# Local value product with tokens on partitions, a column of ones for the softmax sum, split first loads and new instruction orders

### What is the reference?

```python
def local_attention(q, k, v):            # 8 heads of 64, windows of 64 tokens
    ...
    sim = jnp.einsum('bhwid,bhwjd->bhwij', bq, bk)   # own window and the one before
    sim = jnp.where(mask, -jnp.finfo(sim.dtype).max, sim)
    attn = jax.nn.softmax(sim, axis=-1)
    out = jnp.einsum('bhwij,bhwjd->bhwid', attn, bv)
    return out.reshape(b, h, n, d)

def _layer(x, wqkv, qs, ksc, wo, lg, lb, w1, b1, w2, b2):
    h = shift_token(x)
    q, k, v = jnp.split(h @ wqkv, 3, axis=-1)
    ...                                   # heads, l2norm, scales, rotary
    o = local_attention(q, k, v)
    x = x + o.transpose(0, 2, 1, 3).reshape(b, n, INNER) @ wo
    h = layernorm(shift_token(x)) * lg + lb
    a, g = jnp.split(h @ w1 + b1, 2, axis=-1)
    return x + (a * jax.nn.gelu(g, approximate=False)) @ w2 + b2

x = _layernorm(x + attn_ref(x, ...))      # the search layer
x = _layernorm(x + ffn_ref(x, ...))       # _layer twice
```

### Which lines change?

The probabilities are turned undivided. The value product now has tokens on partitions and 65 columns: v carries a column of ones, so its last column is the softmax sum. VectorE takes the reciprocal of that column and multiplies 128x256 values on the way out of PSUM (o_norm), four turns on TensorE (oT) put features on partitions again, and one 128x512 copy (o_f) replaces two of 128x256. The accumulator of the exponentials is no longer asked for. The identity, the columns, and Wq and Wk get a semaphore each; the last moves to another queue, and ScalarE's table-loading exponential is put ahead of its own two loads. The rotary tables are loaded straight into both layers' buffers and scaled by tile (8 steps instead of one of 8 instructions). The counts of idle matmuls differ (29 ahead of the first turn instead of none, 15 in the early search instead of none; 12 at the very start as before), and all orders are new.

```diff
-        x_turn.1+23@0 x_turn.0@1 proj.0+3@0 proj.1@1 spread.0.0+9@0 spread.0.1@1 spread.1.0@2 spread.1.1@3 max.0.0@01
+        x_turn.0+29@0 x_turn.1+2@1 proj.0+3@0 proj.1@1 spread.1.0+10@0 spread.0.0@1 spread.1.1@2 spread.3.1@3 spread.3.0@4
+        max.1.0@01 spread.2.0@5 max.3.0@23 spread.2.1@4 spread.0.1@5 max.2.0+1@23 max.0.0@45 max.2.1@01 max.3.1+4@23 v_proj@6
...
-        load_first x_feat.1 x_feat.0 hi.0 hi.1 mid.0 mid.1 ...
+        warm load_cols load_ident x_feat.0 x_feat.1 hi.0 hi.1 mid.0 mid.1 ...
...
-                pe.wait_ge(*upto("load_first"))
+                pe.wait_ge(*upto("load_ident"))
                 for name in orders["PE"]:
                     kind, *ix = name
-                    if name != orders["PE"][0]:
-                        warm(p.heat[name])
+                    warm(p.heat[name])
...
                     elif kind == "pT":
                         l, j, r = ix
-                        pe.wait_ge(*upto("wnorm", l, j, r))
+                        pe.wait_ge(*upto("wexp", l, j, r))
...
                     elif kind == "o":
-                        l, j, w = ix
+                        l, j, r = ix
+                        pe.wait_ge(*upto("p_feat", l, j, r))
+                        pe.wait_ge(*upto("v_nat", l, j))
+                        for k in range(max(j - 1, 0), j + 1):
+                            pe.wait_ge(*upto("v_mix", l, k))
+                        for c in range(PAIRS):
+                            for w in range(2):
+                                m = mm(z[64 * w:64 * w + 64, c * (DH + 1):(c + 1) * (DH + 1)],
+                                       p_t[:, j % 2, r * PAIRS + c, 64 * w:64 * w + 64], (v_nat if w else v_mix)[:, j % 2, 2 * c + r, :])
+                    elif kind == "oT":
+                        l, j = ix
                         for r in range(2):
-                            pe.wait_ge(*upto("p_feat", l, j, r))
-                        for values in [("v_nat", l, j)] if w else [("v_mix", l, k) for k in range(max(j - 1, 0), j + 1)]:
-                            pe.wait_ge(*upto(*values))
+                            pe.wait_ge(*upto("o_norm", l, j, r))
                         for c in range(PAIRS):
-                            for r in range(2):
-                                m = mm(z[64 * r:64 * r + 64, c * 64:(c + 1) * 64], (v_nat if w else v_mix)[:, j % 2, 2 * c + r, :],
-                                       p_t[:, j % 2, r * PAIRS + c, 64 * w:64 * w + 64])
+                            m = turn(z[:, c * P:(c + 1) * P], o_n[:, j % 2, c, :, :].rearrange("p r d -> p (r d)"))
...
-                            m = A(wexp[:, k, :], z[:, c * P:(c + 1) * P], ACT.Exp, bias=wm[:, j % 2, k:k + 1],
-                                  accum_out=wsum[:, j % 2, k:k + 1])
+                            m = A(wexp[:, k, :], z[:, c * P:(c + 1) * P], ACT.Exp, bias=wm[:, j % 2, k:k + 1])
...
-                        m = A(o_f[:, j % 2, :, 64 * w:64 * w + 64],
-                              bank("o", l, j, w)[:, 0:PAIRS * 64].rearrange("p (c q) -> p c q", c=PAIRS), ACT.Copy)
+                        m = A(o_f[:, j % 2, :, :], bank("oT", l, j).rearrange("p (c q) -> p c q", c=PAIRS), ACT.Copy)
...
                     elif kind == "tables":
+                        l, j = ix
                         dve.wait_ge(*upto("load_layers", 0))
-                        for l in range(LAYERS):
-                            for c in range(4):
-                                m = TT(rot[l][:, c, :, :], tab[:, c, :, :],
-                                       scl[:, l, c, :].unsqueeze(1).broadcast_to([P, T, DH]), ALU.mult)
+                        if l:
+                            dve.wait_ge(*upto("load_layers", LOADS - 1))
+                        x = rot[l][:, :, j, :]
+                        m = TT(x, x, scl[:, :].rearrange("p (l c d) -> p l c d", l=LAYERS, c=4)[:, l], ALU.mult)
...
-                    elif kind == "wnorm":
+                    elif kind == "o_norm":
                         l, j, r = ix
                         here = slice(r * PAIRS, (r + 1) * PAIRS)
-                        dve.wait_ge(*upto("wexp", l, j, r))
-                        dve.reciprocal(wsum[:, j % 2, here], wsum[:, j % 2, here]).then_inc(sem(name), 1)
+                        dve.wait_ge(*upto("o", l, j, r))
+                        z = bank("o", l, j, r)[:, 0:PAIRS * (DH + 1)].rearrange("p (c d) -> p c d", c=PAIRS)
+                        dve.reciprocal(wsum[:, j % 2, here], z[:, :, DH]).then_inc(sem(name), 1)
                         dve.wait_ge(*upto(*name, short=1))
-                        x = wexp[:, here, :]
-                        m = TT(x, x, wsum[:, j % 2, here].unsqueeze(2).broadcast_to([P, PAIRS, P]), ALU.mult)
+                        m = TT(o_n[:, j % 2, :, r, :], z[:, :, 0:DH], wsum[:, j % 2, here].unsqueeze(2).broadcast_to([P, PAIRS, DH]),
+                               ALU.mult)
```

More of the change, by code:

```diff
@@ L74 @@
[L74 to L82, removed]
@@ new lines @@
+        max.6.1@45 pv.0.1@0 gturn.0.2@1 st.3.1@67 max.1.3@45 max.0.3@23 pv.2.1@0 gturn.3.1@6 gturn.1.2@7 out_back@4 pv.1.1@5
+        st.4.1@01 max.2.3@23 pv.3.1@6 st.6.1@45 max.5.2@01 st.5.1@23 pv.4.1@6 pv.6.1@4 st.7.1@01 max.7.2@23 max.6.2@67
+        att_turn.0@5 pv.5.1@4 st.1.2@01 wf.0@5 gturn.2.2@4 st.0.2@23 max.5.3@67 pv.7.1@5 st.2.2@01 max.4.3@23 pv.1.2@6
+        n2_turn.0@7 st.4.2@45 max.7.3@01 gturn.0.3@6 m1.0.0@7 m1.0.1@2 pv.2.2@3 st.5.2@01 gturn.1.3@7 m2.0@2 gturn.3.2@4
+        pv.4.2@5 pv.0.2@6 st.3.2@01 max.6.3@45 st.7.2@23 pv.5.2@6 pv.3.2@0 gturn.3.3@1 att_turn.1@7 h_turn.0.0@6 st.6.2@45
@@ new lines @@
+        st.0.3@23 gturn.2.3@0 wf.1@7 qk.0.0.1@6 qk.0.0.0@7 pv.7.2@4 st.2.3@23 pv.6.2@5 pv.0.3@6 st.3.3@45 st.1.3@23 n2_turn.1@0
+        pv.2.3@1 pv.3.3@4 st.6.3@67 m1.1.1@0 m1.1.0@5 pv.1.3@2 st.4.3@67 st.5.3@45 pv.6.3@3 pv.4.3@0 st.7.3@67 att_turn.2@1
+        m2.1@4 qkT.0.0.1@5 wf.2@1 pv.5.3@4 pv.7.3@2 h_turn.0.1@3 qkT.0.0.0@4 n2_turn.2@5 v.0.0@2 m1.2.1@3 m1.2.0@5 s.0.0@67
+        qk.0.1.0@4 m2.2@5 v.0.1@2 qk.0.1.1@3 pT.0.0.1@5 pT.0.0.0@6 o.0.0.1@5 att_turn.3@7 h_turn.0.2@4 o.0.0.0@6 wf.3@7
@@ new lines @@
+        qk.0.2.0@4 oT.0.0@5 qkT.0.1.0@6 qk.0.2.1@0 wo.0.0@1 qkT.0.1.1@5 shift.0.0@1 n2_turn.3@7 s.0.1@23 m1.3.0@5 m1.3.1@6
+        m2.3@5 v.0.2@1 n_turn.0.0@5 pT.0.1.0@7 pT.0.1.1@6 mg.0.0.1@4 mg.0.0.0@5 mg.0.0.2@0 h_turn.0.3@2 o.0.1.1@3 o.0.1.0@6
+        qk.0.3.0@7 oT.0.1@6 qkT.0.2.1@0 ma.0.0.2@4 qkT.0.2.0@2 qk.0.3.1@3 s.0.2@45 ma.0.0.1@2 wo.0.1@7 ma.0.0.0@6 v.0.3@0
+        mlp2.0.0@1 qkT.0.3.0@2 pT.0.2.1@6 h_turn.1.0@1 shift.0.1@7 pT.0.2.0@3 qk.1.0.1@1 qk.1.0.0@6 qkT.0.3.1@2 o.0.2.0@3
+        o.0.2.1@7 s.0.3@45 oT.0.2@7 v.1.0@0 wo.0.2@7 n_turn.0.1@1 pT.0.3.0@2 shift.0.2@7 pT.0.3.1@3 mg.0.1.1@1 mg.0.1.2@4
@@ new lines @@
+        qkT.1.0.1@5 mg.0.1.0@2 o.0.3.0@3 o.0.3.1@6 n_turn.0.2@7 ma.0.1.1@1 ma.0.1.0@3 ma.0.1.2@4 oT.0.3@2 mg.0.2.2@1 mlp2.0.1@3
+        wo.0.3@2 ma.0.2.2@3 mg.0.2.0@1 h_turn.1.1@0 mg.0.2.1@5 shift.0.3@2 ma.0.2.0@4 qkT.1.0.0@1 qk.1.1.1@0 qk.1.1.0@3
+        ma.0.2.1@1 n_turn.0.3@2 s.1.0@45 mlp2.0.2@1 mg.0.3.0@2 mg.0.3.1@6 mg.0.3.2@7 h_turn.1.2@1 v.1.1@2 ma.0.3.1@6 ma.0.3.0@1
+        ma.0.3.2@7 qk.1.2.0@3 mlp2.0.3@1 qk.1.2.1@6 pT.1.0.1@7 h_turn.1.3@0 qkT.1.1.0@1 pT.1.0.0@4 qkT.1.1.1@5 qk.1.3.1@7
@@ new lines @@
+        qk.1.3.0@3 s.1.1@01 o.1.0.0@2 o.1.0.1@6 qkT.1.2.0@5 v.1.2@2 qkT.1.2.1@6 oT.1.0@4 pT.1.1.1@0 pT.1.1.0@1 s.1.2@67
+        o.1.1.0@1 o.1.1.1@0 qkT.1.3.1@5 v.1.3@4 wo.1.0@2 pT.1.2.1@3 qkT.1.3.0@1 oT.1.1@2 shift.1.0@0 pT.1.2.0@5 s.1.3@67
+        o.1.2.1@1 o.1.2.0@3 wo.1.1@2 pT.1.3.1@1 oT.1.2@3 shift.1.1@2 pT.1.3.0@0 wo.1.2@3 o.1.3.0@0 o.1.3.1@1 n_turn.1.0@3
+        shift.1.2@2 n_turn.1.1@0 oT.1.3@1 mg.1.0.1@3 mg.1.1.0@0 mg.1.1.1@6 mg.1.1.2@7 wo.1.3@1 n_turn.1.2@2 mg.1.0.2@4
+        mg.1.0.0@5 shift.1.3@1 mg.1.2.2@0 ma.1.1.2@2 mg.1.2.1@7 mg.1.2.0@6 ma.1.1.0@5 ma.1.0.0@0 ma.1.0.2@2 ma.1.1.1@4
@@ new lines @@
+        gcopy.2.0.0 gcopy.2.0.1 probs.3.0 raw.0.0 probs.5.0 gcopy.2.1.1 raw.1.0 gcopy.2.1.0 probs.4.0 raw.3.0 gcopy.3.0.0
+        gcopy.3.0.1 raw.4.0 gcopy.0.1.1 probs.7.0 gcopy.0.1.0 raw.5.0 probs.6.0 probs.0.1 raw.7.0 raw.6.0 probs.2.1 probs.1.1
+        raw.0.1 probs.3.1 gcopy.0.2.0 gcopy.0.2.1 lexp.0 raw.2.1 gcopy.3.1.1 out_copy gcopy.3.1.0 gcopy.1.2.0 raw.1.1 probs.4.1
+        raw.3.1 probs.6.1 gcopy.1.2.1 probs.5.1 raw.4.1 raw.6.1 probs.7.1 att_feat.0 raw.5.1 probs.1.2 probs.0.2 gcopy.2.2.0
@@ new lines @@
+        raw.7.1 gcopy.2.2.1 probs.2.2 raw.1.2 n2_feat.0 probs.4.2 relu.0.0 lexp.1 gcopy.0.3.1 relu.0.1 probs.5.2 gcopy.0.3.0
+        raw.2.2 gcopy.3.2.0 gcopy.3.2.1 raw.4.2 raw.0.2 probs.3.2 gcopy.1.3.1 gcopy.1.3.0 raw.5.2 probs.7.2 raw.3.2 att_feat.1
+        h_feat.0.0 probs.6.2 probs.0.3 sq.0.0.1 gcopy.2.3.0 gcopy.3.3.0 sq.0.0.0 probs.2.3 raw.7.2 raw.6.2 gcopy.2.3.1
+        gcopy.3.3.1 probs.3.3 n2_feat.1 lexp.2 raw.0.3 probs.1.3 probs.6.3 relu.1.1 raw.3.3 relu.1.0 probs.4.3 raw.2.3 probs.5.3
@@ new lines @@
```

(95 more changed lines are left out.)

137 lines of the change are left out of this document (39 added, 98 removed).

### What did one profiled run look like?

How to read it: one execution, slowest core, us unless ns; L and a number is a source line. 1 busy time by engine, 2 the same in 40 slices (tenths; PEclk the granted TensorE clock), 3 DMA queues, 4 the chain that set the end, 5 groups by cost and what they waited for, 6 DMA issues and landing times.

```text
span 204.2 us, 6553 instructions; the slowest of 8 cores (198.3 to 204.2 us)
## 1 busy us (share of the span) xinstructions
PE 177.2 (87%) x2466; PEld 128.0 (63%) x2466; DVE 159.7 (78%) x348; ACT 143.3 (70%) x392; POOL 111.6 (55%) x195
## 2 busy tenths in 40 slices
PE   8189969987999988999989788799999899799990
PEld 2154337655788875776854476488676556579990
DVE  1416997999779994569959886895999999965683
ACT  0054555795788895797869756979985989799730
POOL 5310730205163682689987783860699887413363
PEclk9658996999999997999999999999999999999997
DMA  4571956866000000000002112001002002021001
GB/s 97 109 286 52 245 166 122 239 196 235 10 3 3 3 3 3 3 0 3 3 3 53 25 31 51 0 3 29 0 3 55 2 0 55 0 55 27 3 0 53
DMA packets 9050, 11.37 MB, mean 56 GB/s; under 512 B 1550, under 2 KB 6200, under 8 KB 9020
## 3 DMA queue, kind: packets, MB, share of 16 engines
q1 hardware_dynamic: 8588, 10.75, 19.7%
q10 hardware_dynamic: 432, 0.21, 0.5%
HBM read 7.29 MB, written 1.84 MB: 45 GB/s over the span
## 4 chain that ended last, share of the span: by engine, by line
PE 38%; DVE 26%; POOL 17%; issue 7%; ACT 5%; DMA 4%; ACTq 1%; POOLq 0%; DVEq 0%
PE pair L620 34%; DVE work L972 6%; POOL rn L1218 5%; PE pair L623 4%; DMA cols<-in_cols 4%; DVE gm L1085 4%; POOL work L1218 4%; DVE ss L1129 3%; DVE rot L972 2%; DVE wexp L972 2%; DVE wm L1149 2%; POOL rstdl L1218 2%; POOL rstd L1218 1%; DVE s L1095 1%; DVE gate L1202 1%
## 5 line engine op out<-in xcount | busy, mean ns | idle before, releaser
L1085 DVE TENSOR_REDUCE gm<-pair 128x2 f32<-128x1024 f32 x32 | 37.4, 1215 | 3.5 <-PE pair L620 3.1
L620 PE MATMUL pair<-vt,probs 128*64 128x65 f32 x1024 | 36.7, 227 | 2.4 <-issue 1.4
L620 PEld LDWEIGHTS pair<-vt,probs 128*64 128x64 f32 x1024 | 32.9, 140 | 7.9 <-issue 5.0
L825 ACT ACTIVATE probs<-pair 128x1024 f32<-128x1024 f32 x32 | 32.4, 1022 | 5.4 <-PE pair L620 5.1
L1218 POOL TENSOR_TENSOR rn<-rn,neg_half 128x8 f32<-128x8 f32 x16 | 27.5, 1722 | 1.3
L620 PE MATMUL pair<-wqkv,h_t 128*128 128x512 f32 x48 | 25.4, 622 | 0.1
L825 ACT ACTIVATE wexp<-pair,wm 128x128 f32<-128x128 f32 x64 | 22.6, 372 | 0.6 <-DVE wm L1149 0.5
L972 DVE TENSOR_TENSOR work<-pair,rot 128x512 f32<-128x512 f32 x32 | 20.9, 678 | 0.0
L1218 POOL TENSOR_TENSOR work<-work,rn 128x512 f32<-128x512 f32 x16 | 17.6, 1106 | 2.7 <-DVE work L972 2.4
L825 ACT ACTIVATE q_stack<-pair 2x256 bf16<-2x256 f32 (+1 forms) x34 | 12.8, 382 | 4.8 <-PE pair L620 4.3
L825 ACT ACT_TABLE_LOAD x6 | 7.7, 1283 | 10.5 <-PE pair L623 10.4
(11 more groups left out here) (161 smaller groups left out, 393.4 us busy)
## 6 DMA issues: line engine op xcount, KB each, us to landing
v_mix<-v_nat SPq DMA_DIRECT2D x14, 128.0 KB, 2.3
wqkv<-in_wqkv SPq DMA_DIRECT2D x2, 768.0 KB, 9.3
spread<-in_spread SPq DMA_DIRECT2D x2, 384.0 KB, 8.5
parts_scratch<-shared SPq DMA_DIRECT2D x2, 384.0 KB, 4.5
w<-in_w SPq DMA_DIRECT2D x2, 341.0 KB, 8.6
parts_scratch<-shared SPq DMA_DIRECT2D x2, 256.0 KB, 4.7
work<-in_tables SPq DMA_DIRECT2D x1, 512.0 KB, 4.7
wo<-in_wo SPq DMA_DIRECT2D x2, 256.0 KB, 7.7
```

The lines of the kernel that those rows point to most:

```text
L620: return pe.matmul(b_out, lhsT, rhs, start=start, stop=stop, skip_group_check=True)
L825: return act.activation(dst, src, fn, **kw)
L1085: m = dve.tensor_reduce(gm[:, i % STEP_BUFFERS, s % 2, :], bank("max", s, k), AX, ALU.max, negate=True)
```

### What were the times without the change?

| | |
|---|---|
| time, median of 3 (lowest to highest) | 208.75 us (206.75 to 209.03) |
| the profiled execution | 206.26 us, span of its slowest core 204.2 us |
| spans of the 8 cores | 198.3 to 204.2 us |
| busy in the span | PE 177.2, DVE 159.7, ACT 143.3, POOL 111.6 us |
| shares of the chain that ended last | PE 38%, DVE 26%, POOL 17%, issue 7%, ACT 5%, DMA 4% |
| granted TensorE clock, 0 to 10, 10 to 20, 20 to 30 us | 0.85, 0.63, 1.00 |

### What happened to the run time?

Faster: a run takes 3.9% less time than it did.

The kernel after takes 200.33 us (median of 4, 198.94 to 200.77), the kernel before 208.22 us beside it: a ratio of 0.961, 95% interval 0.952 to 0.970, so 7.9 us faster by the medians, 3.9% by the ratio. A run counts as slow when it lies over 1.5% above the fastest of its kernel or when one die runs longer at a lower clock: ratios are of the other runs alone, medians in us of all. The profiled execution took 200.58 us, with spans of 193.4 to 198.8 us over the cores.

A forecast was written before the change was run, and what follows sets the result against it. No single limit: TensorE busy 87%, VectorE 78%, ScalarE 70%, with chain shares of 38%, 26% and 5%. Terms 1.5 + 1 + 2.5 + 1.5 - 1.5 + 1 give 6 us off 208.75: 203 us, range 197.5 to 208.5.

The forecast's parts named there:

- VectorE's relief: Local layers: six old 0.69 us divisions in the chain give way to 0.35 to 0.4 us substitutes, winning about 2.5 us.
- the start, the search and the rotary tables: Gains of about 1.5 us at the start, perhaps 1 us from the search's clock, 1 us from spread-out table products.
- the layers: Local layers: 2.5 us from divisions and 1.5 from accumulators, less 1.5 for the added turns.
- The idle matmuls: Start and search: held clock halves the projections' time, perhaps 1 us more in the search; turns at about 11 us.
- The first loads: Start: early table load and about half the projections' time at a held clock win some 3 us, less 1.5.
- The accumulators: Local layers, ScalarE: 13.6 us of accumulator reads, mostly off the chain, so dropping them wins 1 to 2 us.
- The four turns: Local layers: added turns at 0.44 us per tile, 3.5 us in all, cost about 1.5 us in the TensorE-bound end.
- the split tables: Spread-out table products free some 2 of 5 us of VectorE's chain time; half counted, 1 us.
- The way to the other side: Start: clock falls, idle matmuls take 0.43 us each, turns start at 17 us; with layer handoffs 212 us; slower 0.12.

### Why the time fell inside the range, and which steps of the prediction missed

The change makes the kernel 7.9 us faster (200.33 against 208.22 us, ratio 0.961); 203 us was predicted, 197.5 to 208.5. The main cause is VectorE's relief in the local layers, together with lists of steps laid out for it. From the search's first finished tile to the end the kernel took 124.9 us before and 119.2 us after (means of the cores), and VectorE was busy 99.3 and 93.2 us of it, with the same 26 us of idle time; ahead of that point nothing was won (76.9 and 77.0 us). Given the old division's engine time back as unused products (12.6 us of work, about twice the net relief), the new kernel took 211.94 us, 11.6 us more. The prediction had 3.5 us for the start, the search and the rotary tables, where nothing was left in the end, and 2.5 us for the layers, where the runs show 5.7 us: that the sum came out near is in part luck. Its steps, one by one:

- **VectorE's relief (predicted 2.5 us): right in kind, under-sized.** The prediction held that work taken from VectorE counts only where it stands in the chain of waits, counted the six old divisions there and took off their substitutes. (At the 0.69 us each that it names this leaves 1.9 us; its 2.5 us fit the 4.8 us that the six really take in the chain, where one took 1.38 us.) But work outside this chain counted too: VectorE work came back into the time at 0.92 us per us (11.6 / 12.6). At that rate the net relief of the division, 5.8 us (12.6 less 6.8 us of busy time), is worth some 5.3 us. That is an estimate that takes the price to hold for half the load and away from the place where the work was added, right ahead of the new divisions; it was not measured. That other paths were almost as long as the chain is the likely reason, and was not shown by itself.
- **The relief pays only in lists that leave room for the longer way.** Division, four turns and a copy now follow the value product. With the product alone, put into the old lists, the kernel took 212.76 us (1.025 of before), with TensorE waiting 4.2 us for the copy in front of the product with wo; VectorE had its relief there (93.5 us busy behind the first finished tile), but was idle 37.4 instead of 26 us. With the old product put into the new lists it took 220.86 us (1.063), with TensorE waiting 11.7 us for the division ahead of the turns. In the new kernel TensorE is busy 87.35 of the 90 us from 100 to 190 us, against 80.22 before. The prediction gave the orders no term at all. A new layout for the old product was not tried, so how much lists alone could have won stays open.
- **The idle matmuls (predicted: full clock, 1.5 us at the start with the loads and 1 us in the search won): wrong in sign.** They hold the clock, and on the slowest core the projections take 1.89 us instead of 3.75 us. But 29 of them stand ahead of the first turn, whose input was ready at 6.6 us and which ran at 12.6 us. Without all the added ones the kernel was faster by 4.4 us by the medians (195.91 us) and 5.6 us by the ratios (0.934 of before against 0.961); without those at the first turns alone it took 196.63 us (0.946). And they were hardly needed for the clock: without them the projections took 1.89 us on five of the eight cores too, 2.21 us on the mean. In the kernel after, the idle matmuls started every 0.43 us at first and every 0.21 us from about 6.8 us on. That agrees with the rule behind the step, that activity releases the throttle (the Trainium skill, "TensorE: Matmul & The Clock Gate", section "Part 1: The HAM clock gate"). What failed is the price: the prediction had all 29 at full clock from 5.0 us on and the turns at about 11 us, set 1.5 us against that and the other idle matmuls, and did not ask when the turns' input would be there.
- **The first loads (some 3 us before the idle matmuls are taken off): right at the start, then partly lost.** Put alone on the kernel before, the split loads and the early table load brought the first row maximum 3.0 us earlier (17.6 against 20.6 us on the mean of the cores), but the search's first finished tile only 1.4 us earlier. The time was 0.988 of before (0.983 to 0.993), 2.5 us, from the four lowest of ten runs, and 0.8 us by the median of all ten. In the kernel after the idle matmuls take more than that away: its first row maximum comes at 21.4 us, against 17.4 without the added ones.
- **The accumulators (predicted 1 to 2 us): borne out.** Asking for them again cost 1.1 us by the medians and 2.5 us by the ratios, with overlapping intervals, for 14.0 us of reads; in the traces the stretch from the first finished tile to the end grew by 1.6 us on every core.
- **The four turns (predicted 1.5 us of cost at the end) and the split tables (1 us of gain):** the turns took 0.63 us per tile in the chain, not 0.44; the table products fell from 5.2 to 3.2 us of VectorE time. Neither was priced by itself.
- **The way to the other side (turns at 17 us, 212 us):** its mechanism was half there, as the turns were delayed to 12.6 us, but the idle matmuls ran at full clock from about 6.8 us on.

How the part ahead of the first finished tile divides is told apart only roughly. Without the added idle matmuls the first finished tile comes 6.4 us earlier than before (70.5 us); the loads alone brought 1.4 us of that, and the other 5 us lie in the split tables and the new lists of the search. In the kernel after the idle matmuls give all of it back.

### What carries over to other kernels?

Where several engines are busy three quarters of the time or more, what stands in the chain that ended last can under-price a relief: price an engine's time by giving work to it in the kernel at hand, and mind that the price holds for the place where the work was put. Matmuls run to hold the clock belong where TensorE would otherwise wait; ahead of a step whose input is already there they delay it, here from 7.2 to 12.6 us, whatever the granted clock says. A chain made longer by two hand-overs needs its in-order lists laid out anew, or it loses what the saved work had won, as it did here with the steps put into the old lists.

### What did the runs show of the hardware that was not expected?

- A VectorE product of 128x256 from PSUM took 425 ns and one of 128x512 from there 679 ns: halving the elements saved 37%, not half, and the 0.35 to 0.4 us that the prediction took for it were too little.
- The profiled execution with a granted clock of 0.96 to 0.98 on its cores (192.73 us, without the added idle matmuls) was faster than the one with 0.98 to 1.00 (200.58 us, with them): in the second, 19.1 us of TensorE's busy time were idle matmuls, in the first 8.1 us (means of the cores).
- Accumulator reads of 14.0 us on ScalarE raised its busy time by only 4.6 us (136.8 to 141.4) and the time by 1.1 to 2.5 us: in the record they overlap the exponentials, which take 380 ns each with the read and 379 without.
- The stretch from the search's first finished tile to the end took 119.2 to 119.3 us on every core of the kernel after, and the same without the added idle matmuls; up to that point the cores of one execution differed by up to 5.5 us (74.1 to 79.6 us).
